# Eight graph sweeps on one core: other orders of each sweep's first blocks, and other places of the tail steps

## The edit

`OPENING` lists, for each kind of sweep, which (output, input) blocks come first, as positions in the sweep's order; all of them are singles. What follows is the old rule for the blocks that are left. `HELD` blocks of the last output, and one of the others, stay apart as before. The places of the tail steps become tables by kind and, for many steps, by the tail's number in the sweep; most are later than before. For the two kinds MLP_LAST and CONV_1 the scaled operand is first written whole (`u_full`, in the memory of `row_sums`), then copied to `u_hi`, and VectorE's low half becomes one instruction of 512 columns in place of four of 128. In the last sweep the normalised rows stay in `sum_n` and are stored from there. The diff also holds code for blocks that aren't split (`native`); `HYPER_NATIVE` is empty and no word of `OPENING` asks for one, so that code is not reached.

```diff
-    a, b, c, d, e, f = outs[:6]
-    if sweep and KINDS[sweep - 1] in (MLP_LAST, CONV_1):
-        alone((a, a), (b, a), (c, c), (c, d), (a, b), (b, b), (d, c), (d, d), (e, e), (e, f))
-    elif sweep:
-        alone((a, a), (b, a), (a, b), (b, b), (c, c), (c, d), (d, c), (d, d))
+OPENING = {
+    MLP_U: "00 10 23 33 01 32 11 44 22 45 55 54",
+    MLP_LAST: "00 01 10 23 11 33 32 45 54 55",
+    CONV_1: "00 10 23 01 11 33 44 22 45 32 55",
+    CONV_2: "00 10 01 22 43 50 11 23 20 21 44 45 41 30 42 66 40 51 54 53 32 67 52 55 33 31 76 77",
+    HYPER: "",
+}
+HELD = 2
...
+    for word in OPENING[KINDS[sweep]].split() if sweep else ():
+        i, j = outs[int(word[0])], outs[int(word[1])]
...
+            seq += single(sweep + 1 if "*" in word else sweep, i, j)
...
 TENSOR_PLACES = {
-    MLP_U: {"dense2": 2, "dense3": 4, "natural": 6},
-    MLP_LAST: {"dense2": 2, "natural": 4},
-    CONV_1: {"natural": 3},
+    MLP_U: {"dense2": (3, 4, 4, 4, 4, 4, 4, 1), "dense3": (6, 7, 7, 7, 7, 7, 7, 2), "natural": (11, 11, 11, 11, 11, 11, 11, 5)},
+    MLP_LAST: {"dense2": (3, 3, 3, 3, 3, 3, 3, 2), "natural": (5, 5, 5, 6, 6, 6, 6, 2)},
+    CONV_1: {"natural": (2, 2, 2, 3, 2, 1, 2, 2)},
+    CONV_2: {"natural": (4, 6, 4, 4, 4, 4, 4, 4)},
+    HYPER: {"natural": (1, 0, 0, 0, 0, 0, 0, 4)},
 }
...
 VECTOR_PLACES = {
-    MLP_U: {"evacuate": 0, "operand": 7},
-    MLP_LAST: {"evacuate": 0, "bias": 5, "leaky3": 5, "sum": 5, "moments": 6, "norm": 7, "normalise": 8,
-               "operand": 9, "next_bias": 12},
-    CONV_1: {"evacuate": 0, "sum": 3, "moments": 4, "norm": 6, "normalise": 7, "operand": 8},
+    MLP_U: {"evacuate": 0, "operand": (11, 11, 11, 11, 11, 11, 11, 5)},
+    MLP_LAST: {"evacuate": 0, "bias": (6, 6, 6, 7, 7, 7, 7, 3), "leaky3": (6, 6, 6, 7, 7, 7, 7, 3), "sum": (6, 6, 6, 7, 7, 7, 7, 3), "moments": (7, 7, 7, 7, 7, 7, 7, 3), "norm": (9, 9, 9, 9, 9, 9, 9, 4), "normalise": (9, 9, 9, 9, 9, 9, 9, 5), "operand": (14, 14, 14, 14, 14, 14, 14, 7), "next_bias": 16},
+    CONV_1: {"evacuate": 0, "sum": (2, 2, 2, 3, 2, 1, 2, 2), "moments": (3, 2, 2, 3, 2, 2, 2, 2), "norm": (4, 4, 4, 4, 4, 4, 4, 3), "normalise": (4, 5, 4, 5, 5, 5, 5, 3), "operand": (5, 6, 5, 5, 5, 5, 5, 5)},
+    CONV_2: {"evacuate": 0, "sum": (4, 6, 4, 4, 4, 4, 4, 4), "moments": (6, 9, 6, 6, 5, 6, 6, 6), "norm": (16, 9, 9, 9, 9, 9, 9, 9), "normalise": (16, 11, 11, 11, 11, 11, 11, 11), "operand": (16, 21, 18, 16, 16, 16, 16, 12)},
+    HYPER: {"evacuate": 0, "sum": (1, 0, 0, 0, 0, 0, 0, 4), "moments": 9, "norm": 14, "normalise": 19},
 }
-VECTOR_PLACES |= {CONV_2: VECTOR_PLACES[CONV_1],
-                  HYPER: {"evacuate": 0, "sum": 3, "moments": 4, "norm": 6, "normalise": 7}}
...
                     for c in range(tail.i * TILES, (tail.i + 1) * TILES):
-                        done = nc.scalar.activation(target[:, tile(c)], x_res[:, tile(c)], ACT.Copy,
+                        done = nc.scalar.activation(u_full[:, tile(c)], x_res[:, tile(c)], ACT.Copy,
                                                     scale=scale[:, c:c + 1])
-                    done.then_inc(u_hi_ready, 1)
+                    done.then_inc(u_full_ready, 1)
+                    act.wait_ge(u_full_ready, n - FIRST_NORMED + 1)
+                    nc.scalar.activation(target[:, cols(tail.i)], u_full[:, cols(tail.i)],
+                                         ACT.Copy).then_inc(u_hi_ready, 1)
...
-                    scale = {MLP_LAST: conv1_scale, CONV_1: conv2_scale}[kind]
-                    for c in range(i * TILES, (i + 1) * TILES):
-                        done = nc.vector.scalar_tensor_tensor(low[:, tile(c)], x_res[:, tile(c)], scale[:, c:c + 1],
-                                                              high[:, tile(c)].bitcast(f32), ALU.mult, ALU.subtract)
-                    done.then_inc(u_ready, 1)
+                    source = {MLP_U: natural[:], CONV_2: x_res[:, cols(i)]}.get(kind, u_full[:, cols(i)])
+                    nc.vector.tensor_tensor(low[:, cols(i)], source, high[:, cols(i)].bitcast(f32),
+                                            ALU.subtract).then_inc(u_ready, 1)
```

More of the change, by code:

```diff
@@ L33 @@
 COUNTING_SWEEPS = 4
+HYPER_NATIVE = ()
 def order_of(sweep):
@@ L50, in double @@
     return [(s, i, j, h) for h in range(HALVES) for s in (sweep, sweep + 1)]
[L53 to L59, removed]
+OPENING = {
[6 more added lines that the diff above has]
+HELD = 2
+NATIVE = set()
 def visits(sweep):
     outs = order_of(sweep)
+    shares = sweep + 1 < SWEEPS and KINDS[sweep + 1] != HYPER
     if KINDS[sweep] == HYPER:
-        cols = order_of(sweep - 1)
-        return [v for i in outs for j in cols for v in single(sweep, i, j)]
+        inputs = order_of(sweep - 1)
+        NATIVE.update((sweep, i, inputs[k]) for i in outs for k in HYPER_NATIVE)
+        return [v for i in outs for j in inputs for v in single(sweep, i, j)]
     seq = []
-    def alone(*pairs):
-        for i, j in pairs:
-            seq.extend(single(sweep, i, j))
-    a, b, c, d, e, f = outs[:6]
-    if sweep and KINDS[sweep - 1] in (MLP_LAST, CONV_1):
-        alone((a, a), (b, a), (c, c), (c, d), (a, b), (b, b), (d, c), (d, d), (e, e), (e, f))
-    elif sweep:
-        alone((a, a), (b, a), (a, b), (b, b), (c, c), (c, d), (d, c), (d, d))
+    for word in OPENING[KINDS[sweep]].split() if sweep else ():
+        i, j = outs[int(word[0])], outs[int(word[1])]
+        if "n" in word:
+            NATIVE.add((sweep, i, j))
+        if "+" in word:
+            seq += double(sweep, i, j)
+        else:
+            seq += single(sweep + 1 if "*" in word else sweep, i, j)
     for k, i in enumerate(outs):
@@ L81, in visits @@
         own = outs[first:] if sweep == 0 else outs[first:first + 2]
-        alone(*((i, j) for j in own if (sweep, i, j, 0) not in seq))
-        seq.extend(shared_visits(sweep, i, outs[:first], 2 if k == BLOCKS - 1 else 1 if k else 0))
+        for j in own:
+            if (sweep, i, j, 0) not in seq:
+                seq += single(sweep, i, j)
+        held = outs[first - HELD:first] if k == BLOCKS - 1 else outs[first - 1:first] if k else []
+        later = []
+        for j in outs[:first]:
+            now, then = (sweep, i, j, 0) not in seq, shares and (sweep + 1, i, j, 0) not in seq
+            if now and then and j not in held:
+                seq += double(sweep, i, j)
+            else:
+                seq += single(sweep, i, j) if now else []
+                later += single(sweep + 1, i, j) if then else []
+        seq += later
     return seq
@@ L104, with last_native_use @@
 FIRST_USE = [min(t for t, u in enumerate(USES) if u.granule == g) for g in range(GRANULES)]
+SPLITS = [g for g in range(GRANULES) if LOADS[g // HALVES] not in NATIVE]
+SPLIT_RANK = {g: n for n, g in enumerate(SPLITS)}
+def last_native_use(sweep, j):
+    return max((t + 1 for t, u in enumerate(USES) if u.sweep == sweep and u.j == j and u.granule not in SPLIT_RANK),
+               default=0)
 Tail = namedtuple("Tail", "n sweep i kind done has_part")
@@ L118 @@
 PART = {(x.sweep, x.i): x for x in PARTS}
+assert [x.n for x in PARTS] == [x.n for x in sorted(PARTS, key=lambda x: x.done)]
 def part_slot(i):
@@ L156 @@
 }
-TENSOR_PLACES |= {CONV_2: TENSOR_PLACES[CONV_1], HYPER: TENSOR_PLACES[CONV_1]}
 SCALAR_PLACES = {
-    MLP_U: {"leaky1": 0, "leaky2": 3, "leaky3": 5, "operand": 7},
-    MLP_LAST: {"leaky1": 0, "leaky2": 3, "root": 7, "operand": 9},
-    CONV_1: {"evacuate": 0, "root": 6, "operand": 8},
+    MLP_U: {"leaky1": 0, "leaky2": (4, 5, 5, 5, 5, 5, 5, 2), "leaky3": (7, 8, 8, 8, 8, 8, 8, 3), "operand": (12, 12, 12, 12, 12, 12, 12, 6)},
+    MLP_LAST: {"leaky1": 0, "leaky2": (4, 4, 4, 4, 4, 4, 4, 3), "root": (9, 9, 9, 9, 9, 9, 9, 4), "operand": (14, 14, 14, 14, 14, 14, 14, 7)},
@@ L162 @@
+    CONV_1: {"evacuate": 0, "root": (4, 4, 4, 4, 4, 4, 4, 3), "operand": (5, 6, 5, 5, 5, 5, 5, 5)},
+    CONV_2: {"evacuate": 0, "root": (16, 9, 9, 9, 9, 9, 9, 9), "operand": (16, 21, 18, 16, 16, 16, 16, 12)},
+    HYPER: {"evacuate": 0, "root": 14},
 }
-SCALAR_PLACES |= {CONV_2: SCALAR_PLACES[CONV_1], HYPER: {"evacuate": 0, "root": 6}}
 VECTOR_PLACES = {
-    MLP_U: {"evacuate": 0, "operand": 7},
-    MLP_LAST: {"evacuate": 0, "bias": 5, "leaky3": 5, "sum": 5, "moments": 6, "norm": 7, "normalise": 8,
-               "operand": 9, "next_bias": 12},
-    CONV_1: {"evacuate": 0, "sum": 3, "moments": 4, "norm": 6, "normalise": 7, "operand": 8},
-}
@@ L170 @@
-VECTOR_PLACES |= {CONV_2: VECTOR_PLACES[CONV_1],
-                  HYPER: {"evacuate": 0, "sum": 3, "moments": 4, "norm": 6, "normalise": 7}}
-ROW_DEGREES = DEGREE_TAIL.done + 7
+    MLP_U: {"evacuate": 0, "operand": (11, 11, 11, 11, 11, 11, 11, 5)},
+    MLP_LAST: {"evacuate": 0, "bias": (6, 6, 6, 7, 7, 7, 7, 3), "leaky3": (6, 6, 6, 7, 7, 7, 7, 3), "sum": (6, 6, 6, 7, 7, 7, 7, 3), "moments": (7, 7, 7, 7, 7, 7, 7, 3), "norm": (9, 9, 9, 9, 9, 9, 9, 4), "normalise": (9, 9, 9, 9, 9, 9, 9, 5), "operand": (14, 14, 14, 14, 14, 14, 14, 7), "next_bias": 16},
@@ L173, with place @@
```

(86 more changed lines are left out.)

## What the kernel has to compute

```python
u, v = x, v_feats
for _ in range(3):                       # five products in effect: v, u, v, u, v
    v = mlp(adj @ u, uv_weights)         # three dense 128x128 layers, leaky relu
    u = mlp(adj @ v, vu_weights)
x = layernorm(x + v)
A = adj + I;  d = A.sum(axis=1) ** -0.5
x = layernorm(x + (d[:, None] * A * d[None, :]) @ x @ W1.T + b1)
x = layernorm(x + relu((d[:, None] * A * d[None, :]) @ (x @ W2) + b2))
x = layernorm(x + (adj.T @ x) / adj.sum(axis=0)[:, None])
```

## Where the time went without the edit

| | before |
|---|---|
| median of three runs | 1637.94 us (1636.83 to 1638.52) |
| profiled execution, its own time | 1637.84 us |
| its span in the trace | 1636.1 us |
| TensorE matmul busy | 1562.0 us (95%), 6896 instructions |
| VectorE busy | 1224.3 us (75%) |
| ScalarE busy | 936.8 us (57%) |
| GpSimd busy | 512.0 us (31%) |
| mean granted TensorE clock | 0.989 |
| chain that ended last | PE 72%, DVE 18%, DMA 4%, ACT 3%, issue 2% |

### Its profile

The page is one execution under the profiler, slowest core; times in us unless marked ns, Lnnn a source line. Parts: engine busy times, 40 slices in busy tenths (PEclk is TensorE's granted clock), DMA queues, the critical chain, the costliest instruction groups (busy, mean ns, idle before and its releaser), DMA issues.

```text
span 1636.1 us, 19457 instructions
## 1 busy us (share of the span) xinstructions
PE 1562.0 (95%) x6896; PEld 1253.6 (77%) x6896; DVE 1224.3 (75%) x1613; ACT 936.8 (57%) x1427; POOL 512.0 (31%) x286
## 2 busy tenths in 40 slices
PE   7999999999998999989999899998999988999997
PEld 6788788788886888868888678886888766777775
DVE  6888865868557566576763876669876699999997
ACT  5765655656555565565554555445554555677664
POOL 2155855656555657356571000002000100000000
PEclk9999999999999999999999999999999999999999
DMA  9987655755555565565654556656566677899995
GB/s 344 345 280 257 232 206 200 288 206 206 208 207 208 201 220 196 210 224 180 232 203 158 206 182 221 215 206 235 204 230 210 233 277 262 324 345 364 352 364 199
DMA packets 56173, 394.21 MB, mean 241 GB/s; under 512 B 6416, under 2 KB 7056, under 8 KB 8720
## 3 DMA queue, kind: packets, MB, share of 16 engines
q1 hardware_dynamic: 54432, 390.09, 66.8%
q0 software_dynamic: 640, 2.10, 0.3%
q10 hardware_dynamic: 1008, 0.79, 0.1%
HBM read 390.86 MB, written 2.10 MB: 240 GB/s over the span
## 4 chain that ended last, share of the span: by engine, by line
PE 72%; DVE 18%; DMA 4%; ACT 3%; issue 2%; POOL 1%; ACTq 0%; DVEq 0%
PE acc L738 14%; PE acc L739 14%; PE acc L740 14%; DVE mat_lo L498 11%; PE part L738 8%; PE part L740 8%; PE part L739 8%; DMA raw<-stream 4%; PE tail L649 4%; PE tail L659 2%; ACT mat_hi L397 2%; DVE x_res L573 1%; DVE sum_n L540 1%; DVE stats L551 1%; POOL raw L368 1%
## 5 line engine op out<-in xcount | busy, mean ns | idle before, releaser
L498 DVE TENSOR_TENSOR mat_lo<-raw,mat_hi 128x1024 fp32r<-128x1024 f32 x736 | 1010.0, 1399 | 367.4 <-ACT mat_hi L397 262.9
L397 ACT ACTIVATE mat_hi<-raw 128x1024 fp32r<-128x1024 f32 x608 | 625.9, 1055 | 324.1 <-PE part L740 216.6
L738 PE MATMUL acc<-mat_hi,u_hi 128*128 128x512 f32 x1472 | 614.3, 417 | 33.2 <-DVE mat_lo L498 30.1
L374 POOL TENSOR_TENSOR row_sums<-row_sums,raw 128x512 f32<-128x512 f32 x256 | 472.2, 1845 | 386.9 <-DMA raw<-stream 367.0
L740 PE MATMUL acc<-mat_hi,u_lo 128*128 128x512 f32 x1472 | 577.3, 392 | 0.0
L739 PE MATMUL acc<-mat_lo,u_hi 128*128 128x512 f32 x1472 | 577.3, 392 | 0.0
L738 PEld LDWEIGHTS acc<-mat_hi,u_hi 128*128 128x128 f32 x1472 | 279.1, 190 | 124.5 <-issue 68.8
L739 PEld LDWEIGHTS acc<-mat_lo,u_hi 128*128 128x128 f32 x1472 | 279.1, 190 | 67.7 <-issue 15.7
L740 PEld LDWEIGHTS acc<-mat_hi,u_lo 128*128 128x128 f32 x1472 | 278.5, 189 | 59.7
L738 PE MATMUL part<-mat_hi,u_hi 128*128 128x512 f32 x576 | 227.6, 395 | 7.0 <-DVE u_lo L587 7.0
L739 PE MATMUL part<-mat_lo,u_hi 128*128 128x512 f32 x576 | 225.5, 391 | 0.0
(11 more groups left out here) (67 smaller groups left out, 533.4 us busy)
## 6 DMA issues: line engine op xcount, KB each, us to landing
raw<-stream SPq DMA_DIRECT2D x368, 1024.0 KB, 5.0
x_res<-stream SPq DMA_DIRECT2D x8, 256.0 KB, 9.3
x_res<-stream SPq DMA_DIRECT2D x2, 1024.0 KB, 8.3
out_blocks<-x_res POOLq DMA_DIRECT2D x8, 256.0 KB, 3.9
w<-weights ACTq DMA_DIRECT2D x1, 448.0 KB, 6.4
b_rows<-row_biases ACTq DMA_DIRECT2D x3, 64.0 KB, 6.6
w<-weights ACTq DMA_DIRECT2D x1, 64.0 KB, 5.3
ident<-constants ACTq DMA_DIRECT2D x1, 64.0 KB, 6.3
```

The lines of the kernel that those rows point to most:

```text
L374: nc.gpsimd.tensor_tensor(row_sums[:, here], row_sums[:, here], raw_of(g)[:, t * BLOCK:(t + 1) * BLOCK], ALU.add).then_inc(row_added, 1)
L397: nc.scalar.activation(mat_hi[:, split_slot(g), :], raw_of(g), ACT.Copy).then_inc(hi_done, 1)
L498: nc.vector.tensor_tensor(mat_lo[:, split_slot(g), :], raw_of(g), mat_hi[:, split_slot(g), :].bitcast(f32), ALU.subtract).then_inc(lo_done, 1)
L738: nc.tensor.matmul(target[:], high[:, tile(jt)], hi, start=start, stop=False)
```

## Timing with the edit

| | before | changed |
|---|---|---|
| median, 8 runs each | 1638.59 us (1636.83 to 1642.64) | 1627.97 us (1621.87 to 1632.19) |
| profiled execution, its own time | 1637.84 us | 1628.25 us |
| its span | 1636.1 us | 1626.5 us |
| TensorE matmul busy | 1562.0 us | 1559.2 us |
| VectorE busy | 1224.3 us | 1239.3 us |

The account below looks back on a forecast made before the run. TensorE, busy 95% of the span, was taken as the bound. Of some 50 us of idle time and lowered clock at joints, 11, 6, 4 and 4 us were expected back: 25 us, to 1613 us, range 1597 to 1633 us.

Parts of the forecast that it names:

- the last tail: At joints between sweeps: new orders put independent blocks between a sweep's final tail and the first block needing it; no separate size.
- The forecast's other half: Tail-step places: later places keep an engine's queue from blocking behind a tail step that isn't ready; no separate size.
- the sum: Expected gains at the joint stretches starting at 480, 660, 900, 1080 and 1320 us, together 25 us of some 50 us.
- The sixth sweep: Joint stretch starting at 1080 us: 4 of 7.4 us of idle TensorE and lowered clock expected back.
- The third and fourth sweep: Joint stretches starting at 480 and 660 us: 11 of 14.4 us expected back.
- the way to lose: Longer openings: splits run dry, TensorE stalls 2 to 3 us more in each of seven sweeps; 1655 us, slower 0.09.
- The fifth sweep: Joint stretch starting at 900 us: 6 of 12.4 us expected back.
- The seventh: Joint stretch starting at 1320 us, VectorE busy 59.0 of 60 us: 4 of 16 us expected back.
- the four-piece low operand: Stretch at 1320 us: the only VectorE work said to be removed there, where 4 of 16 us were taken.
- VectorE bounds the last sweeps: At 1320 us VectorE is busy 59.0 of 60 us; from 1380 us on it stays nearly full.
- The eighth: From 1380 us on: VectorE stays nearly full, so no gain was expected.

## Afterwards

### Why the prediction was right in direction and wrong in size

The kernel became faster by 10.6 us (ratio 0.9929, 0.9911 to 0.9948), to 1627.97 us. The forecast was 25 us, to 1613 us, with a range of 1597 to 1633 us. It added up idle time of TensorE and lowered clock at the starts of five sweeps (the third to the seventh) and took part of each as gain.

**The main cause of the measured gain.** In the kernel before, the first two outputs of a sweep completed two uses apart, in the middle of a run of blocks that ScalarE and VectorE had to split. Their tail steps stood 2 to 7 uses behind and blocked in-order queues one after another: TensorE waited 11.3 us for activations of these tails in sweeps two to four, and in the fifth sweep 5.1 us for the operand that the first of them becomes. With the outputs four to six uses apart, the steps placed later and the first reader of that operand six to eight uses further on, the first wait is 1.4 us and the second is gone. New waits for split granules took back part of it, so that all waits of sweeps two to five fell from 20.9 to 15.5 us. The other part of the gain is the granted clock, which had fallen beside the long waits: 10.6 us were lost to it in these sweeps before, 5.1 us in the changed kernel. Of the 9.5 us between the two traces, sweeps two to five hold 8.0 us. The orders without the places took 1655.63 us and the MLP_U places without the orders 1655.3 us, both 0.84% slower than before; the rest of the change alone took 1640.53 us, no difference. So in sweeps two to four the gain belongs to the pair; the fifth sweep's new places were not run without its new order.

**The mechanism was taken for the wrong tail.** The forecast said that independent blocks now lie between the last tail of a sweep and the first block that needs it. In sweeps two to four of the kernel before, the wait for that operand was 0.7 us. The waits table had the right name in it: TensorE waited at a *tail* instruction, for an activation, not at a block's matmul for an operand. The forecast's other half, that later places keep a queue from blocking behind a tail step that isn't ready, was the right one, but only together with the new orders.

**The step that failed: the sum took idle time as gain and priced the longer openings at nothing.** Sweep by sweep the traces give 15.5 us less than the forecast's 25: 7.0 us in the sixth sweep, 5.8 us in the third and fourth, 2.2 us in the second, 0.5 us in the others together. What the sum left out is the work that the new openings bring with them: splits without a pause, and tail steps among them.

*The sixth sweep had the wrong sign.* 4 of 7.4 us were expected back; it became 3.0 us longer. Its new order brings the tail steps of its first two outputs together with a bias step left from the fifth sweep: VectorE has 6 us of them without a split, TensorE runs dry for 4.3 us, and the clock falls beside that wait. With the old order put back there alone, the sweep took 190.6 in place of 194.1 us and the kernel 1620.89 us. Even so the sweep was only 0.6 us shorter than before, not 4.

*The third and fourth sweep.* Of 14.4 us lost at their starts, 11 us were to come back; 5.1 and 0.1 us did. Their waits fell from 8.9 to 4.6 us, and most of what is left is for split granules. When VectorE's split was made half as wide, no wait was left in sweeps two to four, so these waits hang on VectorE's supply. The lost clock at their starts did come back, but the fourth sweep then lost more at its end, where the degrees are summed and TensorE waits for nothing: 5.1 us in place of 1.7. That part is not the joints' doing; in the trace of the kernel that differs only in the sixth sweep's order the two sweeps gave 5.2 and 4.5 us.

*The second sweep* was not in the sum and became 2.2 us longer: its waits grew from 3.0 to 4.1 us, 3.3 us of them now for split granules. The forecast had named this (a longer opening asks more splits than TensorE's pace allows) only as the way to lose, with all or nothing; it happened in part, together with the gain.

**What was right, and what was luck.** The fifth sweep was to give 6 us and gave 5.0, 2.2 us of it in waits and the rest with the clock, as the forecast had counted both; the wait that went was that for the sweep's own first output, not for the last tail. The seventh was to give 4 us and gave 3.6, but not by the reason given, the four-piece low operand made one instruction: with that alone, in the old orders and places, the sweep took 141.9 us against 142.1. The gain came only where both its orders and its places are new (its new order with the old places: 145.8 us). That VectorE bounds the last sweeps was right: with its split at half the width, sweeps six to eight of the kernel before went from 526.6 to 481.8 us. The eighth, where nothing was expected, gave 1.5 us; two traces with its new places have 191.8 and 189.2 us, four with the old ones 193.4 to 196.2 us, so a small gain is likely, but no run changed these places alone.

The sum by sweeps of the two profiled executions is -0.6 - 2.2 + 5.1 + 0.1 + 5.0 - 3.0 + 3.6 + 1.5 = 9.5 us, against 9.6 us between the spans. These are single traces, and the clock makes them differ: the changed kernel's eight runs lie between 1621.87 us, with a mean granted clock of 0.995, and 1632.19 us, with 0.990. That is 8.1 and 16.3 us lost (1 minus the mean, times the span), most of the 10.3 us between them. How the 10.6 us of the medians divide over the sweeps is open to that extent.

### What to carry to other kernels

Look at which instruction waits, not only how long: here a wait at a tail's matmul meant that a step stood too early in its queue, a wait at a block's matmul that its operand or its split was late, and the two are mended at different places. Idle time at a joint is a gain only up to the next resource's pace; when the engine that feeds the joint is near TensorE's pace per use, removing one wait uncovers the other. An order of work and the places of the steps that hang on it had to be changed together here: either alone was slower than the start. And when a wait goes, look at the clock beside it: in the third and fifth sweep the returned clock was worth as much as the shorter waits or more.

### What the runs showed of the hardware

VectorE's split is dearer while GpSimd adds. In the changed kernel, VectorE's groups from 288 to 330 us, with GpSimd adding row sums, and from 1440 to 1600 us, without:

```profile
L559 DVE TENSOR_TENSOR mat_lo<-raw,mat_hi 128x1024 fp32r<-128x1024 f32 x22 | 37.6, 1763 | 3.7 <-ACT mat_hi L453 3.5
```

```profile
L559 DVE TENSOR_TENSOR mat_lo<-raw,mat_hi 128x1024 fp32r<-128x1024 f32 x109 | 128.0, 1219 | 6.8 <-ACT mat_hi L453 5.5
```

1763 against 1219 ns. It holds the other way as well: with VectorE's split at half the width, GpSimd's add went from 1868 to 1448 ns. The Trainium skill, SBUF — State Buffer, section "Who interferes with whom", says that a VectorE instruction with two SBUF inputs contends with a GpSimd instruction that reads SBUF; these traces agree. Within the whole trace of the changed kernel, the 509 splits that no such add overlapped took 1235 ns on average, the 86 that lay wholly within adds 2022 ns. It is why a row of blocks used once outruns the splitters in sweeps two to four: 1763 ns for a split against about 1.35 us for a use.

The granted clock fell without a wait. At the end of the fourth sweep TensorE sums the degrees by 128x1 matmuls between the others. From 875 to 895 us, the changed kernel and the one that differs from it only in the sixth sweep:

```profile
875.00:895.00 20.00, 20.00 (x99) 16.84 (x97) 5.45 (x5) 7.53 (x10) 0.00 (x0) 0.74 0.24 83
```

```profile
875.00:895.00 20.00, 20.00 (x116) 17.25 (x115) 7.81 (x7) 8.46 (x11) 0.00 (x0) 0.91 0.41 143
```

TensorE is busy all the time in both, the program there is the same, and the clock, which is either 2.4 or 1.2 GHz, is granted at 0.74 of full on average in one and at 0.91 in the other. That is 5.2 against 1.8 us of full-clock time lost (1 minus the share, times 20 us), 3.4 of the 4.4 us by which the fourth sweep differs between them. It is not the same in every trace: the kernel with the rest of the change alone held 1.00 from 880 to 910 us.
